# Splitting 192 features as 128 and 64 instead of 96 and 96 in the expert layers of an eight-core fp32 kernel

## What was changed

The features are held as 128 rows and 64 rows. The 64 are turned twice, by two products with the identity, into the lower and the upper half of the partitions. The first layer runs the 128-row products first and then the 64-row ones, two at a time on the two halves of the array, each adding to another PSUM bank. The bias of block 0 moves into the Gelu, that of block 3's router into the copy of the scores. In the slots each chunk of 128 hidden features has a bank of its own (six in all), the turned slot one and the result one, so none of them alternates, and there are six Gelus a slot instead of two. The ones fills are gone.

```diff
+def turn_128_64(pe, ps, bank, x, ident):
+    pe.transpose(ps[:, bank, 0:P], x[:, 0:P], ident[:, :])
+    pe.matmul(ps[0:P // 2, bank, P:2 * P], x[:, P:D], ident[:, :], start=True, stop=True)
+    return pe.matmul(ps[P // 2:P, bank, P:2 * P], x[:, P:D], ident[:, :], start=True, stop=True)
...
 def slot_experts:  first(s)
-                if s >= 2:
-                    pe.wait_ge(gelu_ready.sem, gelu_ready.after(2 * (s - 1)))
                 for f in range(NF):
-                    for c in range(NC):
-                        last = pe.matmul(ps[:, 2 + 2 * (s % 2) + f // HALF, f % HALF * P:(f % HALF + 1) * P],
-                                         w1s[:, s % RING, c, f * P:(f + 1) * P], XT[:, s % 2, c, :], start=(c == 0), stop=(c == NC - 1))
+                    if s >= 1 and f % 2 == 0:
+                        pe.wait_ge(gelu_ready.sem, gelu_ready.after(NF * (s - 1) + f + 2))
+                    pe.matmul(ps[:, HIDDEN_BANK + f, 0:P], w[:, f * P:(f + 1) * P], XT[:, s % 2, 0, :], start=True, stop=False)
+                for pair in range(HALF):
+                    for h, rows in enumerate((slice(0, LOW), slice(LOW, P))):
+                        last = pe.matmul(ps[:, HIDDEN_BANK + 2 * pair + h, 0:P], w[rows, (NF + pair) * P:(NF + pair + 1) * P], XT[rows, s % 2, 1, :],
+                                         start=False, stop=True)
+                    last.then_inc(hidden_in.sem, 1)
...
 def slot_experts:  Gelu, and the copy of the first weights
-                    act.activation(hid[:, s % 2, cols], ps[:, 2 + 2 * (s % 2) + h, 0:HALF * P], ACT.Gelu).then_inc(gelu_ready.sem, 1)
+                    act.activation(hid[:, s % 2, f * P:(f + 1) * P], ps[:, HIDDEN_BANK + f, 0:P], ACT.Gelu,
+                                   bias=own1[:, s % RING, SLOT_W1 - NF + f:SLOT_W1 - NF + f + 1]).then_inc(gelu_ready.sem, 1)
...
-                    dve.wait_ge(hidden_in.sem, hidden_in.after(2 * (s - RING + 1)))
+                    dve.wait_ge(gelu_ready.sem, gelu_ready.after(NF * (s - RING + 1)))
...
 def experts:  first(e)
+                        for p in range(NP):
+                            q = e * NP + p
+                            pe.wait_ge(hidden_ready.sem, g * (E * NF) + (hidden_ready.base + hidden_ready.primed - ring + per_pair * (q + 1)))
+                            for m in range(2):
+                                pe.matmul(dst(2 * p + m), w1[:, e, p, m, :], xt[:, 0, bass.ds(g * N, N)], start=True, stop=False)
+                        for p in range(NP):
+                            for m, rows in enumerate(halves):
+                                last = pe.matmul(dst(2 * p + m), w1[rows, e, p, 2, :], xt[rows, 1, bass.ds(g * N, N)], start=False, stop=True)
+                                if m == 1 or not gated:
+                                    last.then_inc(hidden_in.sem, 1)
...
 def route_tiles:
-                    for c in range(NC):
-                        last = pe.transpose(ps[0:C, t % 2, c * P:(c + 1) * P], normed(t)[:, c * C:(c + 1) * C], k.ident[:, :])
+                    last = turn_128_64(pe, ps, t % 2, normed(t), k.ident)
...
-                dve.memset(xt[C:P, :, :], 1.0)
-                dve.memset(XR[C:P, :, :, :], 1.0).then_inc(ones_ready.sem, 1)
```

More of the change, by code:

```diff
@@ L43 @@
 SLOTS = T + FE - 1
+SLOT_W1 = 3 * FF // 2 + FF // P
 AHEAD = (10, 12, 14)
@@ L312, in finished, with experts @@
                 s.passed(1)
-def experts(k, E, F, xt, w1, w2, W, func, router, tag, w1_up=None):
+def experts(k, E, F, xt, w1, w2, W, func, router, tag, gated=False):
     nc, ps = k.nc, k.ps
@@ L328, in experts @@
     gate_ready = k.count("gate_ready", 2)
-    per_chunk = 1 if w1_up is None else 2
+    per_chunk = 2 if gated else 1
     ring = 4 // per_chunk
+    NP, per_pair = NF * per_chunk // 2, 2 // per_chunk
+    halves = (slice(0, P // 2), slice(P // 2, P))
     with ExitStack() as mem:
         hid = k.buffer(mem, "hidden", [P, 2, NF, N])
-        gate = k.buffer(mem, "gate", [P, 2, N]) if w1_up is not None else None
+        gate = k.buffer(mem, "gate", [P, 2, N]) if gated else None
         with nc.Block() as block:
@@ L340, in first @@
                     def first(e):
[L341 to L344, removed]
-                                for c in range(NC):
-                                    last = pe.matmul(ps[:, (n % ring) * per_chunk + m, 0:N], w[:, e, c, f * P:(f + 1) * P],
-                                                     xt[:, c, bass.ds(g * N, N)], start=(c == 0), stop=(c == NC - 1))
-                            last.then_inc(hidden_in.sem, 1)
+                        dst = lambda n: ps[:, n, 0:N]
+                        for p in range(NP):
[8 more added lines that the diff above has]
+                                    last.then_inc(hidden_in.sem, 1)
                     def second(e):
@@ L373, in _ @@
                     for e in range(E):
-                        if w1_up is None:
+                        if not gated:
                             act.wait_ge(expert_out.sem, g * (E * J) + expert_out.room((e + 1) * J))
@@ L407, in add @@
                                                      ALU.add).then_inc(expert_added.sem, 1)
-                    if w1_up is not None:
+                    if gated:
                         up(0)
                     for e in range(E):
-                        if w1_up is not None and e + 1 < E:
+                        if gated and e + 1 < E:
                             up(e + 1)
@@ L427, in moe @@
         sb = lambda name, shape: mem.enter_context(k.nc.sbuf_tensor(f"{tag}_{name}", shape, F32))
-        xt, W = sb("xt", [P, NC, OWN * P]), sb("weights", [P, k.T, E])
+        xt, W = sb("xt", [P, 2, OWN * P]), sb("weights", [P, k.T, E])
         route_tiles(k, tag, W[:, :, :], xt, alongside)
@@ L431, in moe @@
         k.T = OWN
-        experts(k, E, F, xt, w["w1"], k.w[second or tag]["w2"], W, func, chooser, second or tag, w1_up=w["up"] if gated else None)
+        experts(k, E, F, xt, w["w1"], k.w[second or tag]["w2"], W, func, chooser, second or tag, gated)
         chooser.finished()
@@ L536, in slot_experts @@
     HALF = NF // 2
+    LOW, HIDDEN_BANK, Y_BANK = P // 2, 1, 7
     CHUNKS = [(0, 2), (2, 7), (7, 15), (15, SLOTS)]
     chunk_of = lambda s: sum(s >= end for _, end in CHUNKS)
-    own1, own2 = sb("slot_w1", [P, RING, NC * FF]), sb("slot_w2", [P, RING, NF * D])
-    XS, XT = sb("x_sorted", [P, SLOTS, D]), sb("xt_slot", [P, 2, NC, P])
+    own1, own2 = sb("slot_w1", [P, RING, SLOT_W1]), sb("slot_w2", [P, RING, NF * D])
+    XS, XT = sb("x_sorted", [P, SLOTS, D]), sb("xt_slot", [P, 2, 2, P])
     hid, Y = sb("hidden", [P, 2, NF * P]), sb("y", [P, YRING, D])
-    w1s = own1[:, :, :].rearrange("p r (c f) -> p r c f", c=NC)
     w2s = own2[:, :, :].rearrange("p r (f d) -> p r f d", f=NF)
@@ L545, in slot_experts @@
     x_loaded = [k.landing(f"x_slots_loaded{n}") for n in range(len(CHUNKS))]
-    ones_ready = k.count("ones_row_ready")
     w1_copied, w2_copied = k.count("slot_w1_copied"), k.count("slot_w2_copied")
@@ L576, in turn @@
                 pe.wait_ge(x_loaded[n].sem, x_loaded[n].after(16))
-                if s >= 2:
-                    pe.wait_ge(xt_ready.sem, xt_ready.after(s - 1))
-                for c in range(NC):
-                    last = pe.transpose(ps[0:C, s % 2, c * P:(c + 1) * P], XS[:, s, c * C:(c + 1) * C], k.ident[:, :])
+                if s >= 1:
+                    pe.wait_ge(xt_ready.sem, xt_ready.after(s))
+                last = turn_128_64(pe, ps, 0, XS[:, s, :], k.ident)
                 last.then_inc(x_turned.sem, 1)
@@ L585, in first @@
                 pe.wait_ge(w1_copied.sem, w1_copied.after(s + 1))
-                if s == 0:
-                    pe.wait_ge(ones_ready.sem, ones_ready.after(1))
-                if s >= 2:
-                    pe.wait_ge(gelu_ready.sem, gelu_ready.after(2 * (s - 1)))
+                w = own1[:, s % RING, :]
                 for f in range(NF):
-                    for c in range(NC):
-                        last = pe.matmul(ps[:, 2 + 2 * (s % 2) + f // HALF, f % HALF * P:(f % HALF + 1) * P],
-                                         w1s[:, s % RING, c, f * P:(f + 1) * P], XT[:, s % 2, c, :], start=(c == 0), stop=(c == NC - 1))
-                    if f % HALF == HALF - 1:
-                        last.then_inc(hidden_in.sem, 1)
+                    if s >= 1 and f % 2 == 0:
[6 more added lines that the diff above has]
+                    last.then_inc(hidden_in.sem, 1)
             def second(s):
                 pe.wait_ge(w2_copied.sem, w2_copied.after(s + 1))
-                if s >= 2:
-                    pe.wait_ge(y_ready.sem, y_ready.after(s - 1))
+                if s >= 1:
+                    pe.wait_ge(y_ready.sem, y_ready.after(s))
                 for f in range(NF):
                     if f % HALF == 0:
-                        pe.wait_ge(gelu_ready.sem, gelu_ready.after(2 * s + f // HALF + 1))
```

(73 more changed lines are left out.)

## The program it belongs to

```python
# block 0: argmax routing, 8 experts, F = 768
h = gelu(xt @ w1[e] + b1[e], approximate=False)
y = h @ w2[e] + b2[e]
out = where(expert_idx == e, y, out)
...
# block 2: top 2 of 8 experts, I = 512, weights balanced by the load
h = silu(einsum('th,eih->tei', flat, w1))
outs = einsum('tei,ehi->teh', h, w2)
...
# block 3: top 2 of 5 experts, I = 256, gated
g = einsum('th,ehi->tei', xf, gate_w)
u = einsum('th,ehi->tei', xf, up_w)
y = einsum('tei,eih->teh', silu(g) * u, down_w)
```

## Where the time went without the edit

| | us |
|---|---|
| time, median of 3 runs (lowest, highest) | 1181.54 (1181.02, 1181.6) |
| profiled execution, its own time | 1178.35 |
| its span on the slowest core (all: 1168.8 to 1176.5) | 1176.5 |
| busy: TensorE, its weight loads, VectorE, ScalarE, GpSimd | 868.5, 734.4, 724.8, 414.1, 274.6 |

### One profiled run, no edit

One profiled execution on the slowest core, in us unless ns is written; L12 is line 12 of the kernel. 1 busy time (PEld: TensorE's weight loads), 2 busy tenths in 40 slices (PEclk: granted clock), 3 DMA queues, 4 the chain that ended last, 5 costly groups with the idle time before them and its releaser, 6 DMA issues. The chain is left out here.

```text
span 1176.5 us, 25125 instructions; the slowest of 8 cores (1168.8 to 1176.5 us)
## 1 busy us (share of the span) xinstructions
PE 868.5 (74%) x10060; PEld 734.4 (62%) x10060; DVE 724.8 (62%) x1988; ACT 414.1 (35%) x940; POOL 274.6 (23%) x304
## 2 busy tenths in 40 slices
PE   5568869229996277777887889986686878965538
PEld 1346758219996155565665689985554768944527
DVE  4648865603333289994897579875837862127763
ACT  3347862102221033433221454433238843221012
POOL 1333442140001474532000134431311420000000
PEclk9689989559998599989996999998889886985559
DMA  8260001540002900000000000000000025000000
GB/s 219 78 218 3 3 3 32 191 122 23 21 22 68 311 28 6 3 3 1 1 1 1 1 1 1 2 1 1 1 1 0 1 82 187 1 1 4 4 1 7
DMA packets 23827, 48.69 MB, mean 41 GB/s; under 512 B 7662, under 2 KB 18976, under 8 KB 22912
## 3 DMA queue, kind: packets, MB, share of 16 engines
q1 hardware_dynamic: 22176, 43.94, 12.1%
q0 software_dynamic: 1536, 3.15, 0.8%
HBM read 40.00 MB, written 7.08 MB: 40 GB/s over the span
## 5 line engine op out<-in xcount | busy, mean ns | idle before, releaser
L592 PE MATMUL psum<-f_xt_slot,f_slot_w 128*128 128x128 f32 x552 | 67.4, 280 | 0.0
L592 PEld LDWEIGHTS psum<-f_xt_slot,f_slot_w 128*128 128x128 f32 x552 | 65.4, 197 | 0.5 <-ACT f_xt_slot L623 0.5
L658 DVE TENSOR_TENSOR f_y<-psum,f0b_w 128x192 f32<-128x192 f32 x23 | 8.2, 358 | 68.0 <-PE psum L604 68.0
L604 PE MATMUL psum<-f_slot_w,f_hidden 128*128 128x192 f32 x276 | 48.5, 326 | 0.0
L838 DVE BATCH_NORM_STATS2 bn_stats<-residual 128x6 f32<-128x192 f32 x100 | 35.9, 359 | 18.2 <-POOL residual L1128 15.2
L1122 POOL DMA_INDIRECT taken_rows<-routed_y,token_row x16 | 16.0, 1000 | 126.2 <-POOLq L552 123.6
L604 PEld LDWEIGHTS psum<-f_slot_w,f_hidden 128*128 128x128 f32 x276 | 44.4, 190 | 0.0
L346 PE MATMUL psum<-f_xt,f_w 128*128 128x256 f32 x168 | 42.3, 402 | 0.5 <-PEq L1028 0.5
L2856 PE MATMUL psum<-a_w,a_weighed_t 128*128 128x192 f32 x160 | 32.1, 352 | 13.9 <-ACT a_weighed_t L2908 13.9
L645 DVE COPY f_slot_w<-f0a_w 128x1536 f32 x23 | 21.8, 953 | 29.3 <-PE psum L592 28.6
L1368 PE MATMUL psum<-f_xt,f_wqk 128*128 128x128 f32 (+1 forms) x256 | 36.2, 291 | 3.9 <-DVE f_probs_blocks L1486 3.9
(11 more groups left out here) (514 smaller groups left out, 2522.2 us busy)
## 6 DMA issues: line engine op xcount, KB each, us to landing
f0a_w<-in_f0a_w SPq DMA_DIRECT2D x1, 6144.0 KB, 21.3
f0b_w<-in_f0b_w SPq DMA_DIRECT2D x1, 5376.0 KB, 19.5
f_w<-in_f_w SPq DMA_DIRECT2D x1, 4096.0 KB
tok_x<-in_tok_x SPq DMA_DIRECT2D x4, 896.0 KB, 13.1
f2late_w<-in_f2late_w SPq DMA_DIRECT2D x1, 3072.0 KB, 13.4
routed_x<-tok_zeros SPq DMA_DIRECT2D x1, 2208.0 KB, 18.5
routed_y<-f_y SPq DMA_DIRECT2D x23, 96.0 KB, 1.6
f_x_sorted<-routed_x SPq DMA_DIRECT2D x2, 768.0 KB, 9.3
```

The source lines that it names most:

```text
L592: last = pe.matmul(ps[:, 2 + 2 * (s % 2) + f // HALF, f % HALF * P:(f % HALF + 1) * P], w1s[:, s % RING, c, f * P:(f + 1) * P], XT[:, s % ...
L604: last = pe.matmul(ps[:, 6 + s % 2, 0:D], hid[:, s % 2, f * P:(f + 1) * P], w2s[:, s % RING, f, :], start=(f == 0), stop=(f == NF - 1))
```

## A guess before measuring

TensorE was taken to bound every stretch where the change bites. Slots -7, experts -9 and +2 for their start, routing +4, dropped fills -1.5 summed to -11.5 us, so 1170 us, range 1160 to 1180.

## Timing with the edit

Slower: a run takes 1.2% more time than it did.

The changed kernel takes 1195.43 us (median of 4 runs, 1193.53 to 1198.3) against 1181.57 us (1181.02 to 1183.37): 1.0117 times the time before, 95% interval 1.0093 to 1.0140, or 13.9 us more. 1170 us were forecast, with a range of 1160 to 1180.

The account below looks back on a forecast made before the run.

Parts of the forecast that it names:

- TensorE bounds the slots, both expert loops and the second routing: Wherever the change bites: TensorE busy throughout slots and dense expert loops, going straight from turning to scoring in the second routing.
- half-height products (64 rows, two at a time) overlap: First layer: 64-row records on alternating row halves take 73 ns against 124 ns for full ones, as another stage showed.
- The strongest way to the other side: Split fp32 products do not overlap when accumulating onto whole ones; first layer saves nothing, 1200 us; slower overall given 0.09.
- the price of switching: Slots: going between whole and split array may add 0.1 us to the turning.
- The turn: Slots: one of two transposes becomes four records of about 0.07 us, about 0.2 us more, plus perhaps 0.1 for switching.
- The saving of the first layer: Slots: 12 of 24 records become half-height, saving 0.58 us a slot.
- The factor 0.59: Ratio of 73 ns to 124 ns a record, 64-row against full products in one stage, applied to the halved products.
- Routing: Second routing pass: a turn of 0.64 us at granted clock 0.57 grows about 0.3 us in 16 tiles, 4 us.
- The experts: Dense expert loops: eight of 16 records halved save about 0.7 us an expert, 9 us over thirteen.
- The start: Dense expert loops: the first expert's activation waits for grouped halves, costing about 2 us.
- The 1.5 us that the dropped ones fills were to return: Counted with routing: dropping the ones fills gives back about 1.5 us.
- Single banks and six Gelus: Slots: hidden banks no longer doubled, but the previous slot's second layer hides the six smaller Gelus.

## Review

### Why the prediction was wrong

The main cause of the 13.9 us: the turn of the last 64 features by two products on half the columns splits the array once more in each of 23 slots and each of 16 + 2 routing tiles, and at each change the load of the next weights waits in the trace instead of running under the product before it. With that part of the turn made one whole-array fp32 product, two passes as before but no split, the kernel took 1180.3 us (one run) instead of 1195.43 us; slots fell from 120.3 to 112.1 us and block 2's routing from 34.4 to 26.7 us. Those 8.2 and 7.7 us are more than the whole loss. With it made one whole-array transpose, which also saves the second pass, the kernel took 1174.57 us, 0.9924 times the kernel before (0.9901 to 0.9946) instead of 1.0117 times; the slots took 109.5 us and block 2's routing 23.5 us.

In a steady slot the queue of TensorE's weight loads stands idle for 0.22 us at the split and 0.17 us at the way back. This agrees with the Trainium skill, TensorEngine Tiling (Array Packing), section Key Properties: "Changing tiling mode (not just tile) drains the TensorE".

Point by point:

- That TensorE bounds the slots, both expert loops and the second routing was right: in every run the steady slot and the routing tile grew and shrank with TensorE's records, without a wait for another engine.
- That half-height products (64 rows, two at a time) overlap was right: twelve records took 0.87 us in a steady slot, 73 ns each, as forecast (80 ns as the mean of all slots). The strongest way to the other side, no overlap, was not what happened; that its 1200 us lies nearer to the result than the forecast does is luck.
- The step that failed is the price of switching. The prediction allowed 0.1 us a slot for all switching between whole and split array, a figure that no row of the profile stood behind. The runs show 0.39 us for the group of half-height products and 0.35 us for the split in the turn.
- The turn was forecast to cost 0.3 us more a slot, switching included. It costs 0.46 us more (5.03 us a slot, 4.57 us with one whole-array transpose in its place): 0.35 us is the split (5.03 us against 4.68 us with the same passes on the whole array), 0.11 us the second pass.
- The saving of the first layer, forecast as 0.58 us a slot, came to 0.28 us (5.31 us a slot with whole rows, 5.03 us with half rows). A full overlap, half of the 0.112 us of a whole record, would give 12 x 0.056 = 0.67 us, and one group costs 0.39 us: two more groups, with no product added, cost 0.78 us a slot. The factor 0.59 that the prediction took from another stage was the mean of records inside groups of 16. It holds inside the group here too; what it leaves out is the time that the whole products next to the group lose.
- So a steady slot changed by -0.28 + 0.46 = +0.18 us (4.85 to 5.03 us) where -0.58 + 0.3 = -0.28 us was forecast, and the slots came to +6.0 us where -7 was forecast: 23 x 0.18 = 4.1 us of it in the steady slot, the rest at the two ends. At the start the second turn waits 0.56 us on core 0 for the copy out of the only bank for turned slots, and the first product begins 2.67 us after the first turn, 1.12 us before the change. At the end nothing hides the grouped halves and the six Gelus: the last result comes 2.86 us after the one before it, 1.95 us before the change.
- Routing was forecast to lose 0.3 us a tile and lost 0.74 us (1.15 to 1.89 us): two switches a tile at a granted clock of 0.50, which the routing had before the change too. Of it 0.50 us is the split and about 0.22 us the second fp32 pass (1.39 us a tile with whole-array passes, 1.17 us with a transpose). This is the largest term, +11.2 us.
- The experts were forecast to save 0.7 us each and saved 0.46 us (6.05 to 5.59 us in block 2, 4.75 to 4.29 us in block 3), again short by about the price of one group (8 x 0.108 - 0.39 = 0.47 us, an estimate from the 16 records in 3.45 us before the change and the price of a group in the slots). The start cost more than the 2 us allowed: in block 2 the first two experts, which should have saved 0.9 us, took 2.07 us longer (13.55 us to the third expert's first product, 11.48 us before), and six periods of 0.46 us left the stretch only 0.7 us shorter. The table load and the activation wait for the grouped halves, TensorE idles 1.74 us, and the granted clock, 1.00 just before, is 0.51 for the next 3.5 us.
- The 1.5 us that the dropped ones fills were to return is a term that no run shows: the stretch ahead of block 2's routing took 589.6 us with the fills, 587.8 us in the changed kernel and 589.6 to 590.2 us in four other runs without them.
- Single banks and six Gelus were rightly set aside for the steady slot: with them in place and the turn whole, a slot takes 4.57 us, less than the 4.85 us before. At the two ends of the slots they are not hidden.

### What to carry to other kernels

Count how often a stage goes between whole and split products, and price each group of split products by what it takes in and out (0.39 us here at a granted clock of 1.00) before pricing the overlap (0.056 us for each half-height record). Six half-height products of 128 columns in one group were worth 0.28 us; the split of the turn into two 64-column products cost 0.35 us, more than that. A mean per record read inside a group of split products leaves out part of the price: here it was 73 ns, as in the stage it was read from, and the whole products beside the group still lost time. Look at the idle time of the weight loads and at the whole products next to the group.

### What was not expected of the hardware

- A group of half-height products costs 0.39 us at a granted clock of 1.00, whether it holds four or twelve records (5.03 us a slot with one group, 5.81 us with three).
- The wait lies partly outside the split records: twelve whole records of the first layer took 1.54 us from the first load to that of the halves behind a split turn (291.75 to 293.29 us) and 1.43 us behind a whole one (307.17 to 308.60 us).
- Two fp32 passes of two 64-column products, overlapped, took longer than the same passes in one whole-array product: 0.35 us a slot at a granted clock of 1.00 and 0.50 us a tile at 0.50 in the routing.
- A granted clock between the two levels turns up: 0.81 from 1010 to 1058 us on core 4 and from 1010 to 1052 us on core 5 in the experts of block 2, where one expert after the other took 6.74 us on core 4 against 5.59 us on core 0, at 1.00 (58.2 us in all against 50.0 us). What brings it on stayed open; it was not tried.
